# An audio tower with routed experts: batch loop written out, waits of layer 0 by slot, gate in two halves, one clear of the slot rows

### What does this kernel compute?

```python
for (cw, cb, gw, gb), s in zip(conv_params, (5, 2, 2, 2, 2, 2)):   # 128 channels, 32 groups
    y = conv(h, cw, stride=s) + cb
    h = gelu(group_norm(y) * gw + gb)
h = transpose(h) @ pw.T + pb
x = layernorm(h)
q, k, v = x @ W_Q + b_Q, x @ W_K + b_K, x @ W_V + b_V              # 12 heads of 64
h = h + softmax(causal(q @ k.T / 8)) @ v @ W_O + b_O
x = layernorm(h)
e = argmax(softmax(x @ gate_w + gate_b))                           # 8 experts
h = h + gelu_exact(x @ w1[e] + b1[e]) @ w2[e] + b2[e]
```

### Which lines change?

- The loop over the batch is written out on all engines, so that its index is a constant; the loop over the pairs of heads stays.
- The first four jobs of TOWER each wait for the readers of their own slot, not for all readers of POST.
- The gate's matmuls are cut into two halves of three token tiles, with the matmul of the group average between them. POST has 13 jobs as before, since the filling job goes.
- ScalarE ends POST with a GELU of one column.
- The clears behind the regions at the end, their `ends` tensor and the clear of the spare rows on SyncE go. In their place ScalarE issues one DMA ahead of the first clip, which writes all 25,728 rows of the scratch tensor from `empty_slot`; GpSimd waits for it before the first scatter.

```diff
@@ post_jobs
-             chan, ("gate", (), (DVE_ENGINE,)), group, ("rank", (), (DVE_ENGINE,))]
+             chan, ("gate", (0,), (DVE_ENGINE,)), group, ("gate", (1,), (DVE_ENGINE,)), ("rank", (), (DVE_ENGINE,))]
@@ sync
-            sp.wait_ge(pads_ready, 3)
-            sp.dma_start(slot_dram[SPARE_ROW:SPARE_ROW + 128, :], empty_slot[:, :]).then_inc(slots_cleared, 16)
...
-            with sp.Fori(0, BATCH - 1) as b:
+            for b in range(BATCH - 1):
...
-            wait(sp, "ends_ready", MOE, 0)
-            for e in range(EXPERTS):
-                end = sp.value_load(ends[0:1, e:e + 1], min_val=REGION * e, max_val=REGION * e + BATCH * SEQ)
-                sp.dma_start(slot_dram[bass.ds(end, 128), :], empty_slot[:, :]).then_inc(slots_cleared, 16)
...
-            sp.wait_ge(slots_cleared, 16 * (EXPERTS + 1))
@@ gpsimd, end_of_batch
+                pool.wait_ge(slots_cleared, 16)
                 wait(pool, "slots_ready", POST, 1, b)
...
-            with pool.Fori(0, BATCH - 1) as b:
+            for b in range(BATCH - 1):
@@ scalar
+            act.wait_ge(pads_ready, 7)
+            act.dma_start(slot_dram.rearrange("(t p) d -> p t d", p=128),
+                          empty_slot[:, :].unsqueeze(1).to_broadcast([128, SPARE_ROW // 128 + 1, ROW])
+                          ).then_inc(slots_cleared, 16)
...
-            with act.Fori(0, BATCH) as b:
+            for b in range(BATCH):
...
+                a.activation(spare[:, 30:31], ones_col[:, :], ACT.Gelu_apprx_tanh)
@@ vector
-            with dve.Fori(0, BATCH) as b:
+            for b in range(BATCH):
...
                     elif kind == "gate":
...
+                        first, full = 3 * args[0], 3 - args[0]
+                        src = bank(g, 0)[:, 0:3 * EXPERTS].rearrange("p (t e) -> p t e", e=EXPERTS)
+                        last = v.tensor_tensor(logits[:, first:first + full, :], src[:, 0:full, :],
+                                               gate_b[:, :].unsqueeze(1).to_broadcast([128, full, EXPERTS]), ALU.add)
+                        if args[0]:
+                            last = v.tensor_tensor(logits[0:LASTM, TT - 1, :], src[0:LASTM, 2, :], gate_b[0:LASTM, :],
+                                                   ALU.add)
+                        last.then_inc(S["dve_freed"], 1)
+                        if args[0] == 0:
+                            continue
...
-                        v.tensor_copy(ends[:, :], taken[:, :]).then_inc(S["ends_ready"], 1)
@@ tensor, slot_free
-                if phase != SETUP and n == 0:
+                if phase == TOWER and n < 4:
+
+                    had_it = len(JOBS[POST]) - 4 + n
+                    for engine, name in ((ACT_ENGINE, "act_freed"), (DVE_ENGINE, "dve_freed")):
+                        if n == 0 or engine in JOBS[POST][had_it][2]:
+                            wait(pe, name, TOWER, freed(POST, engine, had_it) - readers(POST, engine), b)
+                elif phase == POST and n == 0:
                     wait(pe, "act_freed", phase, 0, b, pr)
                     wait(pe, "dve_freed", phase, 0, b, pr)
@@ tensor
-            with pe.Fori(0, BATCH) as b:
+            wait(pe, "act_freed", TOWER, 0, 0)
+            wait(pe, "dve_freed", TOWER, 0, 0)
+            for b in range(BATCH):
...
-                        for i in range(TT):
+                        for i in range(3 * args[0], 3 * args[0] + 3):
                             m = tile_rows(i)
-                            dst = bank(g, 0)[0:m, EXPERTS * i:EXPERTS * (i + 1)]
+                            dst = bank(g, 0)[0:m, EXPERTS * (i % 3):EXPERTS * (i % 3 + 1)]
```

More of the change, by code:

```diff
@@ L179, in ring_positions @@
     return positions
+assert JOBS[POST][-1][0] == "rank"
 RING = {f: ring_positions(f) for f in PHASES}
@@ L230 @@
     "onehot_ready": (0, 0, 0, 0, 1),
-    "ends_ready": (0, 0, 0, 0, 1),
     "slots_ready": (0, 0, 0, 0, 1),
@@ L378, in audio_tower @@
         taken = sb("taken", [128, EXPERTS])
-        ends = sb("ends", [128, EXPERTS], i32)
         token_no = sb("token_no", [128, TT])
```

### What does the profiler show before the change?

The page is one execution under the profiler, slowest core; times in us unless marked ns, Lnnn a source line. Parts: engine busy times, 40 slices in busy tenths (PEclk is TensorE's granted clock), DMA queues, the critical chain, the costliest instruction groups (busy, mean ns, idle before and its releaser), DMA issues.

```text
span 1714.4 us, 33776 instructions
## 1 busy us (share of the span) xinstructions
PE 1458.6 (85%) x10358; PEld 983.6 (57%) x10359; DVE 1096.9 (64%) x2506; ACT 772.1 (45%) x1486; POOL 414.9 (24%) x433
## 2 busy tenths in 40 slices
PE   5986799998987799998886899989877999926997
PEld 4432477785433577783433677764335777824665
DVE  5988555557987454558886555569875555735554
ACT  2653455533553455516543555426544555213332
POOL 3000133312000333302000333220001565720222
PEclk7999899997989899998988999989988999957999
DMA  4000122200000222201000222100002434221221
GB/s 89 1 1 1 37 50 53 57 23 29 12 1 1 47 56 55 54 9 40 1 1 1 69 60 50 40 25 16 1 1 64 119 91 100 67 71 31 62 66 32
DMA packets 90734, 67.80 MB, mean 40 GB/s; under 512 B 57529, under 2 KB 81146, under 8 KB 90625
## 3 DMA queue, kind: packets, MB, share of 16 engines
q1 hardware_dynamic: 84866, 57.10, 14.0%
q0 software_dynamic: 5760, 9.36, 1.8%
HBM read 30.05 MB, written 9.44 MB: 23 GB/s over the span
## 4 chain that ended last, share of the span: by engine, by line
issue 39%; PE 39%; DVE 11%; POOL 4%; ACT 3%; DMA 2%; SPq 2%; DVEq 1%; POOLq 0%; ACTq 0%
PE ps L1855 13%; PE ps L1829 5%; PE ps L1841 5%; PE ps L1797 4%; DVE arena L1326 2%; PE ps L1950 2%; PE ps L1804 2%; ACT arena L1020 1%; DVE arena L1297 1%; PE ps L1904 1%; POOL slot_scratch L851 1%; SPq L585 1%; POOL out L916 1%; PE ps L1863 1%; DVE bn L1432 1%
## 5 line engine op out<-in xcount | busy, mean ns | idle before, releaser
L1904 PE MATMUL ps<-arena,cwt 128*128 128x504 f16 (+2 forms) x1776 | 387.9, 377 | 44.6 <-DVE arena L1297 38.2
L1904 PEld LDWEIGHTS ps<-arena,cwt 128*128 128x128 f16 x1776 | 171.1, 101 | 260.9 <-DVE arena L1297 57.8
L1318 DVE TENSOR_REDUCE nmax<-ps 128x1 f32<-128x128 f32 (+5 forms) x288 | 176.8, 614 | 175.1 <-PE ps L1832 175.0
L1855 PE MATMUL ps<-arena 128*128 128x64 f32 (+2 forms) x2016 | 259.3, 269 | 9.3 <-DVE arena L1326 5.1
L1855 PEld LDWEIGHTS ps<-arena 128*128 128x128 f32 (+2 forms) x2016 | 240.9, 188 | 26.0 <-issue 17.8
L1299 DVE TENSOR_TENSOR arena<-arena 128x1008 f16<-128x1008 f32 (+4 forms) x200 | 227.0, 1135 | 6.9
L1326 DVE COPY arena<-ps 128x512 f32<-128x512 f32 (+4 forms) x288 | 155.6, 540 | 85.1 <-PE ps L1841 80.2
L979 ACT ACTIVATE arena<-ps,nmax 128x128 f32<-128x128 f32 (+5 forms) x288 | 180.3, 626 | 38.3 <-DVE nmax L1318 37.9
L1829 PE MATMUL ps<-arena 128*128 128x512 f16 (+6 forms) x780 | 163.0, 312 | 28.9 <-ACT arena L1020 16.2
L1036 ACT ACTIVATE arena<-ps 128x1008 f32<-128x1008 f32 (+1 forms) x112 | 96.0, 866 | 178.8 <-PE ps L1904 178.8
L1841 PE MATMUL ps<-ident,arena 128*128 128x128 f32 (+2 forms) x1008 | 164.9, 281 | 10.6 <-ACT arena L1020 5.7
(11 more groups left out here) (289 smaller groups left out, 2337.8 us busy)
## 6 DMA issues: line engine op xcount, KB each, us to landing
arena<-arena SPq DMA_DIRECT2D x96, 187.5 KB, 2.9
arena<-arena SPq DMA_DIRECT2D x96, 93.8 KB, 2.3
arena<-in_L_ffn_w SPq DMA_DIRECT2D x16, 288.0 KB, 4.6
arena<-in_L_ffn_w SPq DMA_DIRECT2D x8, 576.0 KB, 6.5
arena<-slot_scratch SPq DMA_DIRECT2D x31, 96.5 KB, 1.9
arena<-slot_scratch SPq DMA_DIRECT2D x31, 96.0 KB, 1.9
xa<-in_x POOLq DMA_DIRECT2D x5, 468.8 KB, 4.4
slot_scratch<-empty_slot SPq DMA_DIRECT2D x9, 192.5 KB, 3.3
```

The lines of the kernel that those rows point to most:

```text
L1318: v.reduce_max(nmax[0:m, k_:k_ + 1], slot(g)[0:m, 0:128 * i + m], AX.X, negate=True).then_inc(S["smax_done"], 1)
L1855: last = t.matmul(slot(g)[0:m, Z_AT:Z_AT + DH], probt[k % 2][0:kk, c, 0:m], vt[0:kk, c, DH * hh:DH * hh + DH], start=c == 0, stop=c == i)
L1904: last = t.matmul(bank(g, k)[:, 0:c * PITCH].rearrange("p (r c) -> p r c", c=PITCH), cwt[layer][:, w, tap, :], parts[x][:, f:f + 2 * c - 1 ...
```

### How fast was the old version?

| | |
|---|---|
| median of 3 runs | 1717.95 us (1716.49 to 1719.31) |
| the profiled execution | 1716.16 us, span 1714.4 us |
| TensorE busy | 1458.6 us (85%) |
| VectorE busy | 1096.9 us (64%) |
| ScalarE busy | 772.1 us (45%) |
| GpSimd busy | 414.9 us (24%) |
| chain that ended last | issue 39%, TensorE 39%, VectorE 11%, GpSimd 4%, ScalarE 3%, DMA 2% |

### Did it help?

About level: a run takes 0.35% less time than it did.

The changed kernel takes 1712.15 us (median) against 1718.68 us before; the ratio is 0.9965, with a 95% interval of 0.9952 to 0.9978. One of the first eight executions of the changed kernel took 2820.94 us, for a reason that is not known, and is left out of the ratio.

The account below looks back on a forecast made before the run. Layer 0 was taken as held by the old batch's last reads, after the change by the rank. Boundaries -7, end -2.5, constant waits and jumps -2, clear +4, issue +2: about -5.5 us, to 1712 us, range 1699 to 1738.

Parts of the forecast that it names:

- the sum at the boundaries: Between batches, layer 0 would start 2.4 us earlier at each of three boundaries, 7 us in all.
- the end: At the last scatter's wait, dropping the eight clears would give 2.5 us back, net of the later rank.
- the clear: One 39.6 MB write, about 166 us at 238 GB/s, would run past the first head stacking near 175 us: 4 us charged.
- its issue: Ahead of layer 0, issuing the DMA of 25,728 rows would cost ScalarE 2 us.
- constant waits and jumps: Constant waits and loop jumps might give 2 us more.
- VectorE's copy to `spare`: Between batches, the first matmul of layer 0 starts at 405.67, after this copy, among the old batch's last reads.
- The rival by which the clear would hold up the engines until it drained: In the first batch, the clear delays its issuing engine or the head copies, about 1740 us; slower overall had chance 0.34.

### Why the forecast time was right and several of its steps were not

The main cause: between two clips two things held layer 0 at the same time, the jump back of the batch loop and VectorE's read of a filling job (a matmul whose result nobody needs, which rounds the jobs of a clip up to a multiple of four slots). The change took away both. The lag from the last step of the rank to the first split of the next clip fell from 3.2 us to 0.08 us at each of three boundaries, 9.4 us in all. In the two profiled executions about 5 us of that were lost again in later stages, most of it where TensorE was granted a lower clock, and 3.8 us were left; the medians differ by 6.5 to 6.9 us. The forecast was 1712 us, and 1712.15 us were measured. Of its terms only the sum at the boundaries was near; those for the end, the clear and its issue missed and cancelled out against a loss by the clock for which it had no term. That the time was met this closely is luck.

**The boundaries, forecast at 7 us, plus 2 us for constant waits and jumps.** The sum was near (9.4 us), and so were the starts of layer 0 in the second clip: the forecast put the first matmul at 403.5 and the first split at 406.2, and they came at 403.27 and 405.69. It rightly took VectorE's copy to `spare`, which is the read of the filling job, for one thing that held layer 0. The step that failed is the other one: the jumps were no side item of 2 us, but as strong a limit as that read. The kernel before has, at the end of the first clip, these register and branch records of the batch loop (durations in ns, first and last start), VectorE's in the first block and TensorE's in the second:

```profile
L1395 DVEq COMPARE_BRANCH  x1: 63/63/63, 405.5 to 405.5; - x1
L1395 DVEq FUSED_REGOPS  x1: 63/63/63, 408.6 to 408.6; - x1
```

```profile
L1867 PEldq COMPARE_BRANCH  x1: 3432/3432/3432, 401.9 to 401.9; - x1
L1867 PEldq FUSED_REGOPS  x1: 55/55/55, 405.4 to 405.4; - x1
```

VectorE branches at 405.5 and goes on at 408.6, which is the first split at 408.66; the timeline names a wait for ScalarE there, though that GELU had begun at 406.73 and such a GELU takes 1.2 us. TensorE branches at 401.9 and goes on at 405.4, 0.2 us before the filling job's read ended at 405.6; the profile names only the latter. So each limit hid the other. With the filling job moved ahead of the rank in the kernel before and the loop kept, the lag stayed at 3.04 to 3.28 us and the time at 1718.38 us (ratio 0.9999). With the loop written out and nothing else changed, the lag was 3.98 us and the time 1718.14 us (ratio 1.0015), since ScalarE's table load of 1.28 us came onto the path as well; with that load taken ahead, the filling job's read alone left 2.70 us. With the loop and the filling job both gone (the gate in halves and the table loaded ahead, but still one wait for all slots) the lag was 0.69 us.

The other parts of the change are smaller. The waits by slot take the lag from 0.69 us to 0.08 us. With the gate whole and without the early table load, but with loops written out and waits by slot, it was 1.18 us. The gate in halves counts because it makes the filling job superfluous: without that job, the last read that the whole wait sees is the rank's own.

What happens within the jumps shows in the kernel before on the DMA queues of instructions. Between 401.95 and 405.30 us, within TensorE's jump, and between 406.40 and 407.20 us, within VectorE's, there is one packet each (packets, megabytes, share):

```profile
q8 instruction: 1, 0.02, 1.9%
```

```profile
q14 instruction: 1, 0.01, 4.3%
```

They start 0.9 and 1.0 us after the branches. With the loop written out the instruction queues move nothing between 397 and 424 us. The short loop over the pairs of heads, which stays in both kernels, jumps back far faster: its branch records take some 0.2 us on TensorE (minimum, median and maximum of 20 branches in ns):

```profile
L1930 PEldq COMPARE_BRANCH  x20: 76/208/243, 233.9 to 1457.4; - x20
```

The Trainium skill, page "Runtime: NRT & Kernel Launch", section "Instruction fetch mechanics", says that a taken branch to a page of instructions that isn't loaded forces a fetch before execution goes on. The traces agree, with 3.0 us on VectorE and 3.5 us on TensorE between the branch and the next record and one packet of instructions in each; the packets take 0.6 us and 1.0 us, and what passes in the rest of each jump is not shown.

**Constant waits.** No shorter stage shows: in the first clip the last scores start at 364.54 us in both traces, and at 366.28 us with the loop written out and nothing else changed.

**The end, forecast at 2.5 us.** Nothing. The step that failed compared the wait for the last clip's scatter (13.31 us) with that for the first clip's (10.12 us) and took the eight clears for the difference. The two were counted from different points, the first clip's from the end of GpSimd's last scatter instruction and the last clip's from its start. GpSimd's rows in the kernel before, at the first clip and at the last:

```profile
413.64 2.89 POOL L851 DMA_INDIRECT slot_scratch<-arena,slots  x1 [0.31 <-issue]
426.69 1.13 POOL L856 TENSOR_TENSOR carry<-ones_col 128x1 f32<-128x1 f32 x1 [10.16 <-DMA slot_scratch<-arena,slots]
...
1524.61 2.32 POOL L851 DMA_INDIRECT slot_scratch<-arena,slots  x1 [0.30 <-issue]
1538.00 0.19 POOL L856 TENSOR_TENSOR carry<-ones_col 128x1 f32<-128x1 f32 x1 [11.06 <-DMA slot_scratch<-arena,slots]
```

From the start of the last scatter to GpSimd's next instruction it is 13.05 us in the first clip, without clears, and 13.39 us in the last, with them: there were 0.3 us to win and not 2.5 us. Without the clears the wait was 13.24 us; with them put back into the changed kernel it was 12.34 us, and the part from the last rank to the end was 0.4 to 0.6 us shorter than without.

**The one clear, charged 4 us for the head copies and 2 us for the issue.** Both terms were mis-sized. The issue took 0.51 us for 25,728 rows, and the data had landed 120.8 us later, at about 156 us. The first head copies come at 201 us in both traces, not near 175 us as the forecast had it. Only the issue of three weight loads on SyncE took 4.72 us instead of 1.89 us beside the clear; by the end of the first clip the changed kernel was 0.27 us late. The forecast took the mean rate of the main queue, 238 GB/s; the clear ran at 39.62 MB in 120.8 us, 328 GB/s. With the old clears put back the changed kernel took 1708.75 us (ratio 0.9956), inside the intervals of both its ratios. The rival by which the clear would hold up the engines until it drained did not come.

**What no term had: the clock.** Setting the changed kernel beside the one with the wait for all slots put back, on one chip, the wait by slot brings the first split 0.6 us nearer at each boundary, and yet the kernel is 5.6 us slower (1712.08 us against 1706.51 us), at a mean granted clock of 0.918 against 0.929. On that chip two executions of the changed kernel at 0.923 and 0.925 took 1705.17 us and 1704.65 us, and five at 0.916 to 0.918 took 1711.7 to 1712.8 us, so 7 us go with 0.007 of the clock. In the first measurement the relation was weaker: an execution at 0.923 took 1710.78 us. In the traces of the two kernels it is the projections ahead of the first scores and the end of a clip that are run partly at 1.2 GHz instead of 2.4 GHz, behind idle times of TensorE that both kernels have (2.65 and 2.69 us ahead of the projections of clip 2). That stretch of clip 2 took 28.9 us at a granted clock of 0.76 against 26.5 us at 0.88, and in 17 us around the end of clip 2 the clock was 0.50 against 0.61.

The clock is also part of why a kernel with a lag of 2.70 us (filling job and whole wait back, loops written out, early table load) took 1713.37 us, not the 1716 to 1719 us that its lag asks for: its clock was 0.927. Its distance to the kernel before (5.6 us, where three lags give 1.6 us and the clocks are 0.927 and 0.924) is not fully explained. Why a start 0.6 us earlier leaves TensorE on the lower level more often was not settled.

### What carries over to other kernels?

Where an engine resumes late after a loop's end, look for its branch record and the next one: the profile names as releaser whatever semaphore came last, and a jump of 3 us can hide behind it. When two limits end within a few tenths of a microsecond, taking away either alone shows nothing, and the trial has to take away both. Before two waits are compared, see that both are counted from the same point of the instruction. A gain won at a stage's start is only kept if the later stages keep their clock, so compare the granted clock by stretch before crediting a part of a change.

### What did the runs show of the hardware?

- The jump back of the batch loop cost 3.0 us on VectorE, 3.5 us on TensorE (from the branch record's start to the next register record) and 2.5 us on ScalarE, where it was hidden. The jump back of the short loop over the pairs of heads took 0.3 us on VectorE and on TensorE and 0.14 us on ScalarE, counted the same way.
- One DMA of 25,728 rows of 1,540 bytes was issued in 0.51 us and wrote 328 GB/s. Beside it SyncE took 4.72 us to issue three weight loads that it issued in 1.89 us before; the copies of the heads came after it had landed.
- With waits on constants, ScalarE's table load stood behind the wait for the matmuls and not behind the wait for the affine numbers, as it had in the loop: 1.28 us more on the path, and with a GELU of one column ahead of the wait the lag behind the same filling job was 2.70 us instead of 3.98 us.
- In one kernel, with nothing changed, the granted clock between executions ranged from 0.912 to 0.925 and the time from 1715.27 to 1704.65 us.
